# Scores and the weighing of values for two units at a time in a six-layer local-attention kernel

## The edit

Scores are formed for two units (all 256 tokens of four heads) at once, into both halves of the two `ps_s` banks, with each mask product 512 columns wide; one reduction takes the maxima of both units; the values of both are weighed in one block and copied out by one activation. Exponentials and transposes stay per unit. The offsets and the order of the pieces on every engine are new, and the pipeline is six steps longer. In the front part the search for an earlier user of a bank looks further back. The core of the diff:

```diff
-            for back in range(1, 3 * len(bank)):
+            for back in range(1, 8 * len(bank)):
...
-STEPS = TOTAL + 19
+STEPS = TOTAL + 25
+AHEAD = 3
+RR = 8
...
-    def half_bank(odd):
-        return ps_s[:, odd, 0:2 * P]
+    def half_bank(odd, u):
+        return ps_s[:, odd, u * 2 * P:(u + 1) * 2 * P]
...
+    def groups(t, off):
+        return due(t, off, NU, TOTAL // NU)
...
-            if i >= 2:
-                E.wait_ge(s["prob_t"], i - 1)
+            if i > AHEAD:
+                E.wait_ge(s["prob_t"], i - AHEAD)
...
-        def score(i):
-            u = i % NU
-            E.wait_ge(s["qk_t"], i + 1)
-            if i:
-                E.wait_ge(s["prob"], i)
+        def score(r):
+            E.wait_ge(s["qk_t"], NU * (r + 1))
+            if r:
+                E.wait_ge(s["prob"], NU * r)
             for upper in range(2):
                 for odd in range(2):
-                    E.matmul(half_bank(odd)[upper * WIN:(upper + 1) * WIN, :].rearrange("p (c k) -> p c k", c=2),
-                             ident_bf[r, r], band[r, upper ^ odd, u, :].unsqueeze(1).broadcast_to([WIN, 2, P]),
+                    E.matmul(ps_s[upper * WIN:(upper + 1) * WIN, odd, :].rearrange("p (u c k) -> p u c k", u=NU, c=2),
+                             ident_bf[rows, rows], band[rows, upper ^ odd, :, :].unsqueeze(2).broadcast_to([WIN, NU, 2, P]),
                              start=True, stop=False, skip_group_check=True)
...
+            for u in range(NU):
+                for c in range(GH // 2):
...
-        def attend(i):
-            g, u = divmod(i % UNITS, NU)
-            E.wait_ge(s["prob_t"], i + 1)
-            E.wait_ge(s["v_copied"], i + 1)
-            if i:
-                E.wait_ge(s["attn_t"], i)
+        def attend(r):
+            g = r % NG
+            E.wait_ge(s["prob_t"], NU * (r + 1))
+            E.wait_ge(s["v_copied"], NU * (r + 1))
+            if r:
+                E.wait_ge(s["attn_t"], r)
+            for u in range(NU):
+                i = NU * r + u
...
-        def soften(i):
-            k = i % 2
-            V.wait_ge(s["scores"], i + 1)
-            V.tensor_reduce(negmax[:, k, :].rearrange("p (c o) -> p o c", o=2),
-                            ps_s[:, :, 0:2 * P].rearrange("p o (c k) -> p o c k", c=2), AX.X, ALU.max, negate=True
+        def soften(r):
+            k, first = r % 2, NU * r % RR
+            V.wait_ge(s["scores"], r + 1)
+            V.tensor_reduce(negmax[:, k, :, :].rearrange("p u (c o) -> p o u c", o=2),
+                            ps_s[:, :, :].rearrange("p o (u c k) -> p o u c k", u=NU, c=2), AX.X, ALU.max, negate=True
                             ).then_inc(s["negmax"], 1)
```

More of the change, by code:

```diff
@@ L1352, in local_layers @@
     norm2 = sb("norm2", [P, 2, 2 * GH])
-    rnorm = sb("rnorm", [P, 4, 2 * GH])
+    rnorm = sb("rnorm", [P, RR, 2 * GH])
     by_cos = sb("by_cos", [P, 2, 2 * GC])
@@ L1358, in local_layers @@
     v_shift = sb("v_shift", [P, NG, GC])
-    negmax = sb("negmax", [P, 2, GH])
-    ebias = sb("ebias", [P, 2, GH])
+    negmax = sb("negmax", [P, 2, NU, GH])
+    ebias = sb("ebias", [P, 2, NU, GH])
     prob = sb("prob", [P, 2, GH, P])
@@ L1492, in rotated @@
             G.wait_ge(s["norm2_floor"], i + 1)
-            if i >= 4:
-                G.wait_ge(s["prob"], i - 3)
-            G.tensor_tensor(rnorm[:, i % 4, :], norm2[:, k, :], half[:, :], ALU.pow).then_inc(s["rnorm"], 1)
+            if i >= RR:
+                G.wait_ge(s["prob"], i - RR + 1)
+            G.tensor_tensor(rnorm[:, i % RR, :], norm2[:, k, :], half[:, :], ALU.pow).then_inc(s["rnorm"], 1)
             G.wait_ge(s["qk_by_sin"], i + 1)
@@ L1499, in rotated @@
             kk = turned[:, k, GC:].rearrange("p (h d) -> p h d", d=DH)
-            G.tensor_tensor(kk, kk, rnorm[:, i % 4, GH:].unsqueeze(2).broadcast_to([P, GH, DH]), ALU.mult
+            G.tensor_tensor(kk, kk, rnorm[:, i % RR, GH:].unsqueeze(2).broadcast_to([P, GH, DH]), ALU.mult
                             ).then_inc(s["k_unit"], 1)
         for t in range(STEPS):
-            for q in passes(t, 20):
-                inverse_root(q)
[L1506 to L1510, removed]
+            for i in units(t, 9):
+                rotated(i)
+            for q in passes(t, 32):
+                hidden_lo(q, 1)
+            for q in passes(t, 25):
+                inverse_root(q)
+            for q in passes(t, 31):
                 hidden_lo(q, 0)
@@ L1546, in flip_qk @@
             last.then_inc(s["turned_t"], 1)
-        def score(i):
-            u = i % NU
-            E.wait_ge(s["qk_t"], i + 1)
-            if i:
-                E.wait_ge(s["prob"], i)
+        def score(r):
+            E.wait_ge(s["qk_t"], NU * (r + 1))
+            if r:
+                E.wait_ge(s["prob"], NU * r)
             for upper in range(2):
                 for odd in range(2):
-                    r = slice(WIN * odd, WIN * odd + WIN)
-                    E.matmul(half_bank(odd)[upper * WIN:(upper + 1) * WIN, :].rearrange("p (c k) -> p c k", c=2),
-                             ident_bf[r, r], band[r, upper ^ odd, u, :].unsqueeze(1).broadcast_to([WIN, 2, P]),
+                    rows = slice(WIN * odd, WIN * odd + WIN)
+                    E.matmul(ps_s[upper * WIN:(upper + 1) * WIN, odd, :].rearrange("p (u c k) -> p u c k", u=NU, c=2),
+                             ident_bf[rows, rows], band[rows, upper ^ odd, :, :].unsqueeze(2).broadcast_to([WIN, NU, 2, P]),
@@ L1558, in score @@
                              start=True, stop=False, skip_group_check=True)
[L1559 to L1574, removed]
+            for u in range(NU):
+                for c in range(GH // 2):
+                    for upper in range(2):
+                        for odd in range(2):
+                            rows = slice(DH * odd, DH * odd + DH)
+                            first = u * P + upper * WIN
+                            q_win = qk_t[rows, r % 2, c, first:first + WIN]
+                            k_all = qk_t[rows, r % 2, 2 + c, :]
+                            o = half_bank(odd, u)[upper * WIN:(upper + 1) * WIN, T(c)]
+                            if upper:
+                                k_win = k_all[:, T(u)]
+                            elif u:
+                                k_win = k_all[:, WIN:WIN + P].rearrange("p (w k) -> p w k", w=2)[:, ::-1, :]
+                                o = o.rearrange("p (w k) -> p w k", w=2)
+                            else:
+                                k_win, o = k_all[:, 0:WIN], o[:, 0:WIN]
+                            last = E.matmul(o, q_win, k_win, start=False, stop=True, skip_group_check=True)
@@ L1580, in flip_prob @@
                 E.wait_ge(s["prob_t"], i)
-            E.wait_ge(s["qk_t"], min(i + 2, TOTAL))
+            E.wait_ge(s["qk_t"], min(i + AHEAD + 1, TOTAL))
             for h in range(GH):
@@ L1584, in flip_prob @@
             last.then_inc(s["prob_t_ps"], 1)
-        def attend(i):
-            g, u = divmod(i % UNITS, NU)
-            E.wait_ge(s["prob_t"], i + 1)
-            E.wait_ge(s["v_copied"], i + 1)
-            if i:
-                E.wait_ge(s["attn_t"], i)
[L1592 to L1600, removed]
+        def attend(r):
[6 more added lines that the diff above has]
+                i = NU * r + u
+                for h in range(GH):
+                    o = ps_o[DH * (h % 2):DH * (h % 2) + DH, u * GC + h // 2 * P:][:, 0:P]
+                    vh = slice(h * DH, (h + 1) * DH)
+                    pt = prob_t[:, u, h, :]
+                    if u == 0:
+                        E.matmul(o, v_tok[:, i % VR, vh], pt, start=True, stop=True)
+                    else:
+                        E.matmul(o[:, 0:WIN], v_shift[:, g, vh], pt[:, 0:WIN], start=True, stop=True)
+                        last = E.matmul(o[:, WIN:P], v_tok[:, i % VR, vh], pt[:, WIN:P], start=True, stop=True)
             last.then_inc(s["attn"], 1)
@@ L1606, in w_o_mm @@
                     E.wait_ge(s["dma_o"], 16 * (q // B + 1))
-                E.wait_ge(s["attn_t"], UNITS * q + UNITS - NU + 1)
+                E.wait_ge(s["attn_t"], NG * (q + 1))
                 if q:
                     E.wait_ge(s["hid_read_dve"], 3 * q - 1)
-            else:
-                E.wait_ge(s["attn_t"], UNITS * (q + 1))
             for mt in range(KT):
@@ L1677, in pe @@
         for t in range(STEPS):
+            for q in passes(t, 19):
+                rstd_row_mm(q)
+            for q in passes(t, 21):
+                hidden_mm(q, 2)
+            for q in passes(t, 22):
+                hidden_mm(q, 4)
+            for q in passes(t, 18):
+                var_mm(q)
+            for q in passes(t, 26):
+                w_2_mm(q, 0)
+            for q in passes(t, 27):
+                w_2_mm(q, 1)
+            for q in passes(t, 17):
+                mean_mm(q)
+            for q in passes(t, 20):
+                hidden_mm(q, 0)
+            for q in passes(t, 16):
+                w_o_mm(q, 1)
```

(163 more changed lines are left out.)

## What the kernel has to compute

```python
def attn_layer(x, Wqkv, qs, ksc, Wo):
    q, k, v = split(x @ Wqkv, 3, -1)                 # per head: (b, 16, n, 64)
    q, k = l2norm(q) * qs, l2norm(k) * ksc
    q = q * cos * scale + rotate_half(q) * sin * scale
    k = k * cos / scale + rotate_half(k) * sin / scale
    ...
    sim = einsum('bhwie,bhwje->bhwij', q_win, k_two_windows) * QK_SCALE
    sim = where(mask, -big, sim)
    out = einsum('bhwij,bhwje->bhwie', softmax(sim, -1), v_two_windows)
    return merge_heads(out) @ Wo
def ffn_layer(x, g, bln, W1, b1, W2, b2):
    a, gate = split(layernorm(x) * g + bln @ W1 + b1, 2, -1)
    return a * gelu(gate) @ W2 + b2
for i in range(6):
    x = attn_layer(shift_tokens(x), ...) + x
    x = ffn_layer(shift_tokens(x), ...) + x
```

## The kernel as it stood

| what | value |
|---|---|
| median of 3 runs | 3747.55 us |
| profiled execution, its own time | 3748.91 us |
| its span in the trace | 3747.6 us |
| TensorE matmul (PE) busy | 3447.7 us, 92% |
| TensorE weight load (PEld) busy | 3019.9 us, 81% |
| VectorE (DVE) busy | 2700.4 us, 72% |
| ScalarE (ACT) busy | 2549.3 us, 68% |
| GpSimd (POOL) busy | 2039.9 us, 54% |

### Its profile

The page is one execution under the profiler, slowest core; times in us unless marked ns, Lnnn a source line. Parts: engine busy times, 40 slices in busy tenths (PEclk is TensorE's granted clock), DMA queues, the critical chain, the costliest instruction groups (busy, mean ns, idle before and its releaser), DMA issues. The chain is left out here.

```text
span 3747.6 us, 85444 instructions
## 1 busy us (share of the span) xinstructions
PE 3447.7 (92%) x32080; PEld 3019.9 (81%) x32080; DVE 2700.4 (72%) x5351; ACT 2549.3 (68%) x7091; POOL 2039.9 (54%) x1544
## 2 busy tenths in 40 slices
PE   5898889928999999999999999999999999999997
PEld 4787777716888888888888888888888888888886
DVE  2358777776777787777877778767787777877773
ACT  1554455406877777777777777777777777787774
POOL 5325453345655566555565555655556555565652
PEclk8687778658999999999999999999999999999998
DMA  3110000001000010000100001000010000100000
GB/s 112 50 32 29 29 29 4 4 20 49 18 2 2 10 45 19 2 2 10 40 24 2 2 10 37 27 2 2 10 37 27 2 2 10 37 26 7 4 7 23
DMA packets 26935, 75.60 MB, mean 20 GB/s; under 512 B 4025, under 2 KB 9753, under 8 KB 25497
## 3 DMA queue, kind: packets, MB, share of 16 engines
q1 hardware_dynamic: 21360, 52.89, 4.3%
q0 software_dynamic: 4864, 16.78, 1.4%
q10 hardware_dynamic: 304, 0.47, 0.0%
HBM read 65.94 MB, written 4.19 MB: 19 GB/s over the span
## 5 line engine op out<-in xcount | busy, mean ns | idle before, releaser
L1495 POOL TENSOR_TENSOR rnorm<-norm,half 128x8 f32<-128x8 f32 x384 | 684.4, 1782 | 1149.8 <-DVE norm L1927 1149.8
L1750 ACT ACTIVATE prob<-ps_s,ebias,rnorm 128x128 f32<-128x128 f32 x1536 | 681.3, 458 | 39.3 <-DVE ebias L1939 38.1
L1932 DVE TENSOR_REDUCE negmax<-ps_s 128x4 f32<-128x512 f32 x384 | 264.2, 688 | 404.8 <-PE ps_s L1574 404.4
L1497 POOL TENSOR_TENSOR turned<-by_cos,turned 128x512 f32<-128x512 f32 x384 | 515.3, 1342 | 0.0
L1740 ACT ACTIVATE qk_t<-ps_t 128x512 f32<-128x512 f32 x384 | 230.9, 601 | 271.4 <-PE ps_t L1545 271.4
L1520 PE MATMUL ps_qk<-w_hi,x_hi 128*128 128x512 f32 x768 | 333.1, 434 | 70.9 <-DVE turned L1919 56.8
L1614 PE MATMUL ps_f<-attn_t,w_o 128*128 128x128 f32 x3072 | 358.7, 275 | 0.0
L1614 PEld LDWEIGHTS ps_f<-attn_t,w_o 128*128 128x128 f32 x3072 | 350.5, 192 | 0.1
L1946 DVE TENSOR_TENSOR prob<-prob,rinv 128x512 f32<-128x512 f32 x384 | 322.2, 839 | 13.2
L1658 PE MATMUL ps_f<-lin_hi,w_hi 128*128 128x256 f32 (+1 forms) x1056 | 312.0, 295 | 6.4 <-DVE state L2008 6.4
L1750 ACT ACTIVATION_READ_ACCUMULATOR prob<-ps_s,ebias,rnorm 128x1 f32 x1536 | 315.3, 205 | 0.0
(11 more groups left out here) (263 smaller groups left out, 9685.4 us busy)
## 6 DMA issues: line engine op xcount, KB each, us to landing
w_raw<-in_w_qkv SPq DMA_DIRECT2D x24, 768.0 KB, 4.7
w_raw<-in_w SPq DMA_DIRECT2D x12, 693.0 KB, 4.5
w_o<-in_w_o SPq DMA_DIRECT2D x6, 1024.0 KB, 4.8
w_raw<-in_w SPq DMA_DIRECT2D x6, 768.0 KB, 4.2
x_tok<-in_x SPq DMA_DIRECT2D x8, 256.0 KB
kept<-x_t SPq DMA_DIRECT2D x8, 256.0 KB
w_raw<-kept SPq DMA_DIRECT2D x8, 256.0 KB, 2.7
out<-rows_out SPq DMA_DIRECT2D x8, 256.0 KB, 2.2
```

Of the source, the lines that this page charges most:

```text
L1495: G.tensor_tensor(rnorm[:, i % 4, :], norm2[:, k, :], half[:, :], ALU.pow).then_inc(s["rnorm"], 1)
L1497: G.tensor_tensor(turned[:, k, :], by_cos[:, k, :], turned[:, k, :], ALU.add).then_inc(s["turned"], 1)
L1750: last = A.activation(prob[:, k, h, :], half_bank(h % 2)[:, T(h // 2)], ACT.Exp, bias=ebias[:, k, h:h + 1], scale=rnorm[:, i % 4, h:h + 1] ...
L1932: V.tensor_reduce(negmax[:, k, :].rearrange("p (c o) -> p o c", o=2), ps_s[:, :, 0:2 * P].rearrange("p o (c k) -> p o c k", c=2), AX.X, AL ...
```

## A guess before measuring

The prediction took TensorE's own time and waits in the layer stage as the bound. Entry costs 38 plus waits 20 minus 8 for the deeper pipeline gave 50 us less: 3700 us, between 3655 and 3765.

## Timing with the edit

Run time went down by 2.9%.

The changed kernel took 3636.95 us (median of 4 runs, 3633.93 to 3639.36) against 3746.31 us for the kernel before, measured again beside it (3748.64 and 3748.44 us beside the later runs): ratio 0.9706, 95% interval 0.9689 to 0.9723, which is 109 us less. The profiled execution's span is 3638.1 us.

What follows compares the result with a forecast made beforehand.

Steps and rivals of the forecast that it cites:

- entry costs of small blocks: Layer stage, TensorE: one entry fewer each for scores and values, plus wider masks, saves 0.2 us per pair, some 38 us.
- the waits that go: Layer stage: of some 54 us that TensorE waits for VectorE to read ps_qk, 15 to 25 us go; 20 us summed.
- TensorE's own time and its waits: Layer stage: TensorE, busy 489 of 500 us, sets the pace; merged vector and scalar work is off the path.
- The rival: Rival in the follow-up with split blocks: gain lies in semaphores, one reduction, shorter vector work; time within 10 us of 3637.
- The end: End of the layer stage: the pipeline, six steps deeper, costs 8 us.
- The way to the other side: Layer stage: uneven steps make TensorE wait an additional 1.5 us per pass of 48, taking back 72 us: 3770 us.

## Afterwards

### Why the direction was right and the size was not

The main cause of the 109 us is that TensorE works a pair of units off with three changes of array form instead of six (the full array for v, quarters for masks and scores, halves for the values): from the last product of v to the transposes a pair took 3.00 us and now takes 2.64 us, 0.36 x 192 = 69 us. With the pair's blocks split again, in the same orders, the kernel took 3712 us instead of 3637 us; 52 of these 75 us are the changes themselves with the narrower masks, and the rest lies in other places of the step.

The second cause is that TensorE waits less where GpSimd holds up VectorE, 39 us. GpSimd forms the low parts of the hidden activations in two subtractions of 128x768, 1.82 us each. In one step of each pass the tiny product on VectorE that makes the biases of the exponentials started beside them and took 1.56 us instead of 0.16, ending with the second one to 0.01 us; behind it stands the rotation that frees ps_qk, the accumulator of q and k that TensorE needs next. Cutting the two subtractions short gave 54 us in the kernel before (3749 to 3694 us) and 15 us in the changed one (3637 to 3622 us).

Together these are 108 us. From the first product of v to the last the stage is 127 us shorter, so 19 us more were gained there and not isolated; the tail after the last product of v is 12 us longer, and the stage began 6 us later, which varies from run to run. That the two causes add up so closely is in part chance: with GpSimd's subtractions cut short everywhere, the new orders without the pair cost 32 us (3694 to 3726 us), and the pair in these orders gained 104 us (3726 to 3622 us), 35 us more than its changes of form.

Two terms of the forecast's sum failed. The entry costs of small blocks were put at 38 us and measured 69 us; the waits that go were put at 20 us, for the wrong reason, and measured 39 us. The forecast of 50 us less, 3700 us with 3655 us as its lower end, was short mainly by these two.

Point by point:

- TensorE's own time and its waits set the pace, and merged vector and scalar work counts for nothing by itself: right. The rival, that the gain is in signals and reductions, fell with the split blocks, which kept those merged and lost 75 us.
- Entry costs of small blocks, 38 us: the mechanism was right and the term was mis-sized; it measured 69 us. The prediction counted, per pair, one entry into the masks (0.09 us), one into the values (0.08 us) and 0.03 us for the wider masks, and took the products of scores and values as fixed. But three changes of form went, at 0.11 us each, and part of their price stood inside the blocks' lengths: 32 scores take 0.97 us where twice 16 took 1.08, and the values of two units take 1.11 us where 0.58 and 0.66 stood. The count should have been of all changes of form on the path.
- Waits, 20 us of 54: they came to 39, and the mechanism was wrong. The prediction put them down to a reduction ahead of the rotation and expected more TensorE work in between, and the new orders, to cover them. The trace of before already held the answer: the biases' product of 128x4, 0.16 us by its median, took 1.56 us there and ended with GpSimd's low parts. With units instead of pairs in the new orders the kernel took 3777 us and the wait was back; with GpSimd's work then cut short it took 3726 us. So the orders help only together with the pair, which leaves every second step without a biases' product.
- The end, 8 us for the longer pipeline: 12 us measured.
- The way to the other side, uneven steps and long reductions making TensorE wait 72 us more: it did not come. The reduction of a pair took 1.22 us, near the estimated 1.3, but the step in which it stands also has about 1 us more of masks, scores and values to cover it, and the wait for ps_qk fell from 38.1 to 5.9 us in 2000 us.

### What to carry to other kernels

Where TensorE sets the pace with many small products, count the changes between full array, halves and quarters along its order, price one from two neighbouring blocks in the timeline, and batch equal forms together; a block's own length hides part of the price, so compare one long block with two short ones before taking the products as fixed. When a wait appears once per period, look for the one instruction that is many times its median, and for what ends at the same instant on another engine: here a tiny product on VectorE waited for GpSimd, and what helped was a step in which the two do not meet.

### What the runs showed of the hardware

A VectorE product of 128x4 with both inputs in SBUF took up to 1.74 us instead of 0.16 us while a GpSimd subtraction of 128x768 ran, and ended with it to 0.02 us in every step shown; a reduction out of an accumulator bank ran beside the same subtraction at its usual 0.69 us. Four masks of 512 columns in the quarters of the array took 0.24 us together, as long as one full-array product of 512 columns (0.23 us), and four of 256 columns 0.13 us, so that the quarters run side by side at either width. A change between the full array, quarters of 64x64 and halves of 128x64 cost TensorE 0.11 to 0.12 us at full granted clock.
